# Small steps of an attention and expert kernel moved to other slots of the batch's order

### What does this kernel compute?

```python
# x: (16, 512, 128), 16 heads of width 8, latent width 64
Q      = (x @ Wq.T).reshape(b, t, h, d)
lat_k  = x @ Wk_down.T;  lat_v = x @ Wv_down.T
q_lat  = einsum('bthd,hdl->bthl', Q, q_to_latent)
logits = einsum('bthl,bsl->bhts', q_lat, lat_k) / sqrt(64), causal
attn   = softmax(logits)
heads  = einsum('bhtl,hld->bthd', einsum('bhts,bsl->bhtl', attn, lat_v), v_up)
x      = layernorm(x + heads.reshape(b, t, 128) @ Wout.T)
# 8 experts of width 256, each token goes to the two largest gates
top, sel = top_k(x @ w_gate, 2);  p = softmax(top)
y      = sum_k p_k * ((silu(x @ w1[sel_k]) * (x @ w3[sel_k])) @ w2[sel_k])
out    = layernorm(x + y)
```

### What does the change do?

All the edits move small pieces in the order of a batch; no piece is added or left out. The projections of `far` go from (0,2), (0,6) and (1,0) to (0,4), (0,8) and (1,2), and their copies, rests and the two stack loads with them: q (1,4) as before, k (1,7) to (2,0); the third part of k on GpSimd (1,0) to (1,1). The maxima's transpose goes from (3,2) to (3,4), the out projection from (3,7) to (3,8), the residual from (3,3) to (3,4) on VectorE. The choice of experts is taken in three slots instead of one, ranks and places later. The statistics are taken at the start of the next batch. The eight scatters of a batch, one per GpSimd slot from the twelfth, become four in the last slots and four in the first of the next batch. SyncE stores the padding one batch later and loads the first job rows earlier. The final layer norm starts three jobs later and its stores four.

```diff
                       .then_inc(s_ew, 16)
+                if not b.exists and prev.exists:
+                    sp.wait_ge(s_pl, PLAN)
+                    sp.wait_ge(s_sct, TT * TOP * 16 * CHUNKS[0][1])
+                    sp.wait_ge(s_pad, 16 * (X + 1))
+                    for n in range(XR):
+                        load_rows(n)
                 if prev.exists:
...
                 if prev.exists:
-                    if not b.exists:
-                        sp.wait_ge(s_pl, PLAN)
-                        sp.wait_ge(s_sct, TT * TOP * 16 * CHUNKS[0][1])
-                        sp.wait_ge(s_pad, 16 * (X + 1))
-                        for n in range(XR):
-                            load_rows(n)
                     store_heads(prev, 3)
...
                         store_recip(prev)
-                if b.num == CHUNKS[0][1] + 2:
+                if b.num == B - 1:
                     sp.wait_ge(s_padi, 1)
...
                     load_results(b)
-                for b in final_at(n, XR + 2 + 22):
+                for b in final_at(n, XR + 2 + 26):
                     store_out(b)
-            outs = len([b for b in range(HIDDEN) if FIRST_B + XR + 24 + int(PACE * b) < JOBS])
+            outs = len([b for b in range(HIDDEN) if FIRST_B + XR + 28 + int(PACE * b) < JOBS])
             for b in range(outs, HIDDEN - RB):
...
                 sp.wait_ge(s_o[u], 16 * len(range(u, B, RB)))
+
+        FIRST_SCATTER = 16
...
             def step(b):
-                prev, far, done = b.plus(-1), b.plus(2), b.plus(-2)
+                prev, far, done, late = b.plus(-1), b.plus(2), b.plus(-2), b.plus(-3)
                 if isinstance(b.num, int) and 0 < far.num < STACK:
...
                                            pattern=pattern, channel_multiplier=-1).then_inc(s_tri, 1)
-                    place = TRI * g + v - (TRI * QUADS - TT * TOP)
-                    if place >= 0 and done.exists:
-                        scatter(done, place)
+                    slot = TRI * g + v
+                    if slot >= FIRST_SCATTER and done.exists:
+                        scatter(done, slot - FIRST_SCATTER)
+                    if slot < TT * TOP - (TRI * QUADS - FIRST_SCATTER) and late.exists:
+                        scatter(late, TRI * QUADS - FIRST_SCATTER + slot)
...
                         clear_future(g, v)
-                        if (g, v) in ((0, 4), (1, 0)) and far.exists:
+                        if (g, v) in ((0, 4), (1, 1)) and far.exists:
                             last_part(g)
...
                     last.then_inc(s_xt, 1)
-                if (g, k) in ((0, 2), (0, 6)) and far.exists:
-                    w = int(k == 6)
+                if (g, k) in ((0, 4), (0, 8)) and far.exists:
+                    w = int(k == 8)
                     if w == 0:
...
                     pe.matmul(misc[:], (wqT, wkT)[w][:], xT[:], start=True, stop=True).then_inc(s_proj, 1)
-                if (g, k) == (1, 0) and far.exists:
+                if (g, k) == (1, 2) and far.exists:
                     pe.wait_ge(s_rest, 2 * far.num + 2)
...
                     last.then_inc(s_v, 1)
-                if (g, k) == (1, 3) and done.exists:
+                if (g, k) == (1, 5) and done.exists:
                     transpose_x1(done)
-                if (g, k) == (1, 5) and done.exists:
+                if (g, k) == (1, 7) and done.exists:
                     gate_logits(done)
-                if (g, k) == (1, 9) and done.exists:
+                if (g, k) == (2, 4) and done.exists:
                     count_ranks(done)
-                if (g, k) == (3, 2) and nxt.exists:
+                if (g, k) == (3, 4) and nxt.exists:
                     pe.wait_ge(s_rm, nxt.num + 1)
...
                     pe.transpose(misc[0:H * TT, 0:P], row_max[:].rearrange("p h i -> p (h i)"), ident[:]).then_inc(s_nmt, 1)
-                if (g, k) == (3, 7) and prev.exists:
+                if (g, k) == (3, 8) and prev.exists:
                     project_out(prev)
...
                             act.activation(xT[:], misc[:], ACT.Copy).then_inc(s_xtc, 1)
-                        if (g, k) == (1, 0) and far.exists:
+                        if (g, k) == (1, 2) and far.exists:
                             act.wait_ge(s_v, far.num + 1)
...
                                .then_inc(s_vc, 1)
-                        if (g, k) in ((0, 5), (0, 9)) and far.exists:
-                            w = int(k == 9)
+                        if (g, k) in ((0, 7), (1, 0)) and far.exists:
+                            w = g
                             act.wait_ge(s_rest, 2 * far.num + w + 1)
                             act.activation(qk_parts[w][:, 1, :], qk_rest[w][:], ACT.Copy).then_inc(s_mid, 1)
-                        if (g, k) in ((0, 2), (0, 6)) and far.exists:
-                            w = int(k == 6)
+                        if (g, k) in ((0, 4), (0, 8)) and far.exists:
+                            w = int(k == 8)
                             act.wait_ge(s_proj, 2 * far.num + w + 1)
...
                             act.activation(qk_parts[w][:, 0, :], misc[:], ACT.Copy).then_inc(s_hi, 1)
-                        if (g, k) in ((1, 4), (1, 7)) and far.exists:
-                            load_stack(far, int(k == 7))
+                        if (g, k) in ((1, 4), (2, 0)) and far.exists:
+                            load_stack(far, g - 1)
                         if ob.exists and k == 1 and og % 2 == 0:
...
                             act.activation(heads_out[:, og], attn[:], ACT.Copy).then_inc(s_oc, 1)
-                        if (g, k) == (3, 2) and nxt.exists:
+                        if (g, k) == (3, 4) and nxt.exists:
                             act.wait_ge(s_nmt, nxt.num + 1)
...
                             act.activation(max_parts[:, 0, :], misc[0:H * TT, 0:P], ACT.Copy, scale=-1.0).then_inc(s_nm0, 1)
-                        if (g, k) == (1, 3) and done.exists:
+                        if (g, k) == (1, 5) and done.exists:
                             copy_x1T(done)
-                        if (g, k) == (1, 8) and done.exists:
+                        if (g, k) == (2, 1) and done.exists:
                             make_odds(done)
-                        if (g, k) == (0, 3) and done.exists:
+                        if (g, k) == (0, 5) and done.exists:
...
                 for q in range(HIDDEN_GROUPS):
-                    at = FIRST_B + 10 + int(PACE * (RB * q + RB - 1))
+                    at = FIRST_B + 13 + int(PACE * (RB * q + RB - 1))
                     if n == at and n < JOBS:
...
             for q in range(len(GROUPS)):
-                at = FIRST_B + 10 + int(PACE * (RB * q + RB - 1)) if q < HIDDEN_GROUPS else JOBS
+                at = FIRST_B + 13 + int(PACE * (RB * q + RB - 1)) if q < HIDDEN_GROUPS else JOBS
                 if at >= JOBS:
...
                             dve.tensor_copy(heads_out[:, og], attn[:]).then_inc(s_oc, 1)
-                        if (g, m) in ((0, 1), (0, 3)) and far.exists:
-
-                            w = int(m == 3)
+                        if (g, m) in ((0, 2), (0, 4)) and far.exists:
+
+                            w = int(m == 4)
                             dve.wait_ge(s_hi, 2 * far.num + w + 1)
                             dve.tensor_tensor(qk_rest[w][:], misc[:], qk_parts[w][:, 0, :], ALU.subtract).then_inc(s_rest, 1)
-                        if (g, m) == (1, 2) and done.exists:
+                        if (g, m) == (1, 3) and done.exists:
                             choose_largest(done)
+                        if (g, m) == (1, 4) and done.exists:
                             choose_index(done)
+                        if (g, m) == (2, 0) and done.exists:
                             choose_mark(done)
-                        if (g, m) == (2, 0) and done.exists:
+                        if (g, m) == (2, 2) and done.exists:
                             rank(done)
-                        if (g, m) == (2, 1) and done.exists:
+                        if (g, m) == (2, 3) and done.exists:
                             place_rows(done)
+                        if (g, m) == (2, 4) and done.exists:
                             place_shares(done)
-                        if (g, m) == (2, 2) and prev.exists:
+                        if (g, m) == (2, 1) and prev.exists:
                             invert_denominators(prev)
-                        if (g, m) == (0, 2) and done.exists:
+                        if (g, m) == (0, 3) and done.exists:
                             normalize_x1(done)
-                        if (b.num, g, m) == (CHUNKS[0][1] + 1, 2, 3):
+                        if (b.num, g, m) == (CHUNKS[0][1] + 1, 3, 0):
                             plan(0, 0)
...
                                .then_inc(s_nmp, 1)
-                        if (g, m) == (3, 3) and prev.exists:
+                        if (g, m) == (3, 4) and prev.exists:
                             add_residual(prev)
```

(12 more changed lines are left out.)

### What did one profiled run look like?

The page is one execution under the profiler, slowest core; times in us unless marked ns, Lnnn a source line. Parts: engine busy times, 40 slices in busy tenths (PEclk is TensorE's granted clock), DMA queues, the critical chain, the costliest instruction groups (busy, mean ns, idle before and its releaser), DMA issues.

```text
span 1105.6 us, 23478 instructions
## 1 busy us (share of the span) xinstructions
PE 913.6 (83%) x7527; PEld 460.8 (42%) x7527; DVE 725.2 (66%) x1788; ACT 609.9 (55%) x1371; POOL 550.1 (50%) x714
## 2 busy tenths in 40 slices
PE   3579888888788888888898888969799999998870
PEld 1233334334344343443443434322366556665440
DVE  2575658878777777778877787754255645556652
ACT  1115647655566566665765655545445545555765
POOL 3102323654636536466455354463455775558652
PEclk9856889989889898899998998885899999999895
DMA  4434259454453544545644536121232332226445
GB/s 115 102 75 110 86 114 257 122 136 127 108 137 119 130 131 114 129 129 134 151 132 115 151 93 137 57 72 39 80 87 66 85 104 81 81 72 178 136 141 152
DMA packets 123446, 126.71 MB, mean 115 GB/s; under 512 B 22940, under 2 KB 103330, under 8 KB 120256
## 3 DMA queue, kind: packets, MB, share of 16 engines
q1 hardware_dynamic: 110528, 83.11, 26.3%
q10 hardware_dynamic: 4096, 25.17, 12.1%
q0 software_dynamic: 8704, 16.93, 4.6%
HBM read 59.66 MB, written 65.75 MB: 113 GB/s over the span
## 4 chain that ended last, share of the span: by engine, by line
PE 47%; DVE 11%; DMA 11%; POOL 9%; ACT 8%; issue 8%; SPq 4%; ACTq 1%; POOLq 0%; DVEq 0%
PE attn L765 11%; PE maxs L888 8%; DVE part_max L1195 8%; DMA parts_k<-k_parts 7%; PE maxs L713 6%; PE score L906 4%; PE score L688 4%; PE misc L830 4%; ACT probs L972 4%; POOL expert_rows L627 2%; PE maxs L899 2%; POOL probs L584 2%; POOL expert_results L653 2%; PE misc L834 2%; PE misc L808 1%
## 5 line engine op out<-in xcount | busy, mean ns | idle before, releaser
L972 ACT ACTIVATE probs<-score 128x512 f32<-128x512 f32 x640 | 363.2, 598 | 300.1 <-PE score L688 252.0
L1195 DVE TENSOR_REDUCE part_max<-maxs 128x8 f32<-128x1024 f32 x320 | 388.4, 1220 | 176.2 <-PE maxs L740 173.2
L584 POOL TENSOR_SCALAR_AFFINE_SELECT probs<-probs 128x512 f32<-128x512 f32 (+1 forms) x320 | 175.7, 549 | 363.4 <-ACT probs L972 362.1
L688 PE MATMUL score<-q_stack,k_stack 51*128 51x512 bf16 (+3 forms) x1024 | 265.5, 332 | 42.3 <-ACT probs L972 31.2
L713 PE MATMUL maxs<-k_stack,q_stack 48*128 48x512 bf16 (+3 forms) x1024 | 234.3, 334 | 26.8 <-DMA k_stack<-parts_k 14.7
L765 PE MATMUL attn<-probs,v_aug 128*32 128x512 f32 (+3 forms) x2048 | 225.4, 517 | 4.3 <-DVE heads_out L1304 2.8
L653 POOL DMA_INDIRECT expert_results<-q_stack,res_to x144 | 145.1, 1007 | 105.9 <-issue 53.0
L738 PE MATMUL maxs<-ahead,rows_of 64*128 64x256 bf16 (+1 forms) x640 | 163.9, 277 | 0.0
L713 PEld LDWEIGHTS maxs<-k_stack,q_stack 48*128 48x128 bf16 x1024 | 76.1, 99 | 203.6 <-issue 121.1
L888 PE MATMUL maxs<-w,k_stack 128*128 x288 | 154.0, 617 | 0.8 <-ACT k_stack L1024 0.7
L627 POOL DMA_INDIRECT expert_rows<-image,row_i x128 | 126.7, 990 | 26.3 <-issue 25.0
(11 more groups left out here) (159 smaller groups left out, 1057.4 us busy)
## 6 DMA issues: line engine op xcount, KB each, us to landing
heads<-heads_out SPq DMA_DIRECT2D x64, 256.0 KB
q_stack<-parts_q ACTq DMA_DIRECT2D x32, 384.0 KB, 5.6
k_stack<-parts_k ACTq DMA_DIRECT2D x32, 384.0 KB, 6.5
rows<-expert_rows SPq DMA_DIRECT2D x144, 65.0 KB
probs<-expert_results SPq DMA_DIRECT2D x32, 256.0 KB, 3.6
parts_q<-q_parts SPq DMA_DIRECT2D x16, 384.0 KB, 2.5
parts_k<-k_parts SPq DMA_DIRECT2D x16, 384.0 KB, 2.5
x<-_attn_hidden_states_dram SPq DMA_DIRECT2D x16, 256.0 KB, 3.0
```

The costliest lines, as they stand in the source:

```text
L584: pool.affine_select(out=blocks, in_=blocks, compare_op=ALU.is_ge, fill=0.0, base=0, pattern=pattern, channel_multiplier=-1).then_inc(s_tr ...
L688: return pe.matmul(bank[:, c0:c0 + T - P * j], ks[lo:lo + R, HP * g + pr, P * j:P * j + P], qs[lo:lo + R, HP * g + pr, P * j:T], start=sta ...
L972: act.activation(probs[:, g % 2, k, :], score[:, k % 2], ACT.Exp).then_inc(s_exp, 1)
L1195: dve.tensor_reduce(part_max[:, kind, :, at:at + 4], maxs[:, (g * MB + m) % 2].rearrange("p c (i t) -> p c i t", t=P), AX.X, ALU.max)\
```

### What were the times without the change?

| | |
|---|---|
| median of the runs | 1105.16 us |
| profiled execution, its span | 1107.38 us, 1105.6 us |
| TensorE (PE) busy | 913.6 us, 83% |
| VectorE (DVE) busy | 725.2 us, 66% |
| ScalarE (ACT) busy | 609.9 us, 55% |
| GpSimd (POOL) busy | 550.1 us, 50% |
| mean granted TensorE clock | 0.885 |
| one batch (third k part at 404.76 us and at 449.99 us) | 45.2 us |
| PE and DVE busy, 340 to 440 us | 86.11 us, 75.96 us |
| PE's wait for the marks of the choice, ahead of the ranks | 9.5 us, 13 times |
| ACT's wait for the store of the k parts, 400 to 500 us | 7.4 us, twice |

### What was predicted before the run?

TensorE, with the stops in its in-order queue, was taken to bound the attention stage. Removed stops of 58 us, less 18, 8 and 2 us given back, left about 30, taken as 26: 1079 us, range 1060 to 1102.

### Did it help?

The edit cost 4.8% of the run time.

The changed kernel takes 1154.02 us (median of ten runs, 1150.97 to 1157.82), against 1104.03 us for the kernel before in the same rounds: ratio 1.0475, 95% interval 1.044 to 1.0509. The ratios here leave out executions in a slower state, so they differ a little from the quotients of the medians. The kernel is slower by 50 us, where 1079 us was forecast.

A forecast was written before the change was run, and what follows sets the result against it.

The forecast's parts named there:

- the residual's new wait: Head of the next batch: transposes need the residual, now added behind the last maxima unit; about 1.2 us in 15 batches, 18 us.
- its gain of 26 us: Whole kernel: about 30 us left after the give-backs, some returning as waits for ScalarE's exponentials, so 26 us taken.
- the out projection's own move: Attention stage: the out projection gets one more step, so 7 us of its 10.7 us of waits are counted as removed.
- 58 us of stops: TensorE's in-order queue in the attention stage: the sum of all waits the moves were to remove, 58 us.
- the projection's wait for its copy: TensorE: the projection no longer stands two steps behind the transposes whose ScalarE copy it needs; 13.7 us in 15 waits removed.
- The maxima's transpose: TensorE in the attention stage: this transpose gets two more steps, which removes 12.7 us of waits.
- the ranks: Choice of experts: ranks come later than the choice, which removes the table's 9.5 us.
- The wait for ScalarE's exponentials: TensorE's 31.2 us behind ScalarE, which stands 3.8 us a batch behind the k parts' store; a third, 10 us, counted removed.
- gave back 8 us: VectorE, 76% busy, with denominators wanted two steps earlier though loaded later: some 8 us return as waits for maxima units.
- The last stage: Last stage: normalisation starts three jobs later and two half batches of ScalarE work move into the tail; 2 us slower.
- The strongest way to slower: The k stack, loaded later, lands after the maxima want it in every batch: 3 us a batch, 45 us, giving 1125 us.

### Why was the prediction wrong?

**The main cause.** The residual is added behind VectorE's last maxima unit instead of ahead of it, and the next batch opens on TensorE with transposes into the PSUM bank that the residual reads. TensorE, which runs its queue in order, stands there for 1.7 us at 12 batch heads, 20.2 us in all (1.8 us before). With out projection and residual put back in their old slots the changed kernel fell from 1154.0 to 1112.4 us; with only the residual moved in the kernel before, that one rose from 1107.8 to 1145.7 us. The one run shows that this pair of moves carries most of the loss, the other that the residual's slot alone is enough for 38 us.

**Which steps failed.** Two terms of the forecast were wrong. It priced the residual's new wait at 18 us; putting the pair of moves back brought 41.6 us, so about 24 us were missing there. And it took the other moves to bring 44 us net (its gain of 26 us without the 18; 7 of the 44 were for the out projection's own move); with the pair put back the changed kernel is 8 us slower than the one before, so 52 us were missing there. The slowdown of 50 us is mostly the residual, but the larger part of the error of some 75 us is the gain that did not come.

**The new wait was foreseen, its price was not.** The prediction worked out about 1.2 us a batch in 15 batches, 18 us, from a unit of 1.22 us and an add of 0.68 us against 0.43 us of attend work. The trace has 1.7 us in 12 batches, 20.2 us. The mechanism was right; that the sum of the wait came out close is in part luck, since the stop was taken too short and the batches too many. It was mis-sized as a cost: 38 us in the kernel before, 41.6 us in the changed one. The missing part goes with the clock. Behind the wait the granted clock stands at about 0.5, the 1.2 GHz level, for up to about 7 us, and a q projection takes 1140 ns (median) where it takes 644 ns with the residual back. From 140 to 680 us the mean granted clock was 0.91 before, 0.84 after, 0.88 with the pair of moves put back. For the one piece moved in the kernel before, wait and busy time add up to the growth of the span: TensorE's wait for the residual grew from 1.8 to 20.2 us, its busy time for the same 7527 matmuls from 913.6 to 930.7 us, together 35.5 us, and the span grew by 35.6 us; the changes of its other waits (6.7 us more for ScalarE's exponentials, less at other places) about cancel. That split of the cost into wait and clock is bookkeeping from two traces; no run kept the wait and took the clock's fall away.

The Trainium skill, page "TensorE: Matmul & The Clock Gate", section "HAM oscillation — how this bites in real kernels", describes a kernel in which a wait recurs in every tile, so that the change of the clock is paid in every tile and not once. By that account the trace agrees: all 24 q projections of the changed kernel from 140 to 720 us took 1057 ns or more, one pair behind the head of each of 12 batches. The waits of the page's kernel are longer, 3 to 5 us for a DMA; here 1.7 us at most was enough, and this measurement decides for this case.

**The gain from the removed waits was counted and mostly did not come.** The prediction summed 58 us of stops that the moves would take away. What became of them is read best in the changed kernel with out projection and residual back in their old slots and the inversion of the denominators two VectorE slots later; it takes 1112.9 us, 0.4% above the one before. Two stops did go: the projection's wait for its copy (13.7 to 0.8 us) and the out projection's for the heads (10.7 to 1.3 us). But the second went with the out projection in its old slot too, so it is not the move of the out projection that took it away, as the prediction had it; the likely reason, tested by no run, is that GpSimd makes the heads behind fewer scatters. The maxima's transpose kept most of its wait (12.7 and 10.2 us), the ranks theirs (9.5 and 7.5 us). The wait for ScalarE's exponentials did not fall by a third (31.2 us before, 30.2 in the changed kernel, 34.8 in this one). The prediction had put it down to a stop of ScalarE of 3.8 us in each batch behind the store of the k parts; the kernel before has that stop 6 times from 140 to 740 us, 17.0 us in all, and though it is no longer among ScalarE's waits in the changed kernel, TensorE's wait stayed. In exchange waits for VectorE's maxima units came, 11.3 us before and 39.8 us in this kernel. TensorE's time without a matmul did not fall: 192.0 us before (span less busy), 200.4 us in this kernel.

The step that failed is the one that added the stops up as if each were time. TensorE's queue waits for the same VectorE and ScalarE at the next place when it is let through at this one. The prediction gave back 8 us for this; 28.5 us were measured at the maxima units alone. That the removed stops turned into these is read from the totals; no run shows it move by move.

**The denominators.** The prediction saw that they are wanted earlier and loaded later and had that in the same 8 us. VectorE waited 44.7 us for them in 13 batches. What that costs depends on the residual: with the residual late, inverting them two slots later brought 13 us and storing the last heads earlier 20 us; with the residual in time, inverting them later brought nothing clear of the noise (1112.4 and 1112.9 us), although VectorE had still been waiting 45 us. The wait is real and on the chain that the trace gives, and it is not the main cause. The intervals of the 13 and the 20 us overlap (ratios 1.0209 to 1.0358 and 1.0168 to 1.0303), so whether the two edits differ at all stays open, and so does why the denominators cost time only beside the late residual.

**The last stage** was priced at 2 us slower. From the first expert matmul to the end it took 2.5 us less (309.2 to 306.7 us), inside the noise of the runs.

**The strongest way to slower** that was named, a k stack that lands too late in every batch, did not happen: TensorE's wait for that stack was 15.4 us after and 14.7 us before, 13 us of it one wait at the start.

### What carries over to other kernels?

Where a shared PSUM bank is freed by a slow engine's add and the next batch opens with a write to it, put that add ahead of the slow engine's last long unit: the same add one unit later cost 38 us here. Price a new stop of the bottleneck engine by the wait and by the matmuls behind it at the lower clock; here the two were about equal (18.4 and 17.1 us). And don't sum the waits that a change removes: look at what the engines it waits for, VectorE at 76% busy here, will ask of it at the next place.

### What did the runs show of the hardware?

A stop of only 1.7 us at the head of a batch, with TensorE busy 84% of the stretch from 140 to 680 us, was followed in the stretch shown by about 7 us at a granted clock of 0.51, beginning some 2 us after the work had started again, not at the stop itself. In the changed kernel the clock fell within 3 us behind all 12 such stops from 140 to 720 us, and in the kernel before with only the residual late behind 11 of 12. Stops of at most 0.37 us at the head were followed by a fall in 2 of 12 batches in the kernel before and in none of 12 in the changed kernel with out projection and residual put back. The kernel before also stops at the projection, for up to 1.2 us and 13.7 us in all in 15 batches; its q projections took 697 ns in the median (592 to 1071 ns), against 1140 ns in the changed kernel. And with the residual in time VectorE could stand 45 us in all for a DMA without measurable cost to the kernel (with the residual late, taking that wait away brought 13 or 20 us), while TensorE's 20 us cost twice that.
